# Output products of a first cross attention: three f32r terms in place of one fp32 product, with the folded weights computed over eight banks

## The edit

The weighed context `oT` is now split in two f32r halves, and so is `fold`. ScalarE's copies (`copy_oT`, and the fold's copies) write the high halves. VectorE gets a new step, `low_o`, once per quad between `mean_k` and `sum_q`, and in the setup sixteen subtractions for the low half of `fold`. `project_y` runs twelve f32r products per quad in place of four float32 ones. The fold products go over eight PSUM banks in place of two, and the high half of `Wq` is written by ScalarE in place of VectorE.

```diff
             def _(pe):
                 for h in range(H):
-                    if h >= 2:
-                        pe.wait_ge(fold_sb, h - 1)
-                    nc.tensor.matmul(bank[b_k + h % 2][:, 0:D], wvT2[:, h, :], wo2[:, h, :], start=True, stop=True).then_inc(folded, 1)
-                pe.wait_ge(fold_sb, H)
-                pe.wait_ge(wq_cut, 2 * NQ)
+                    if h >= 8:
+                        pe.wait_ge(fold_low, h - 7)
+                    nc.tensor.matmul(bank[h % 8][:, 0:D], wvT2[:, h, :], wo2[:, h, :], start=True, stop=True).then_inc(folded, 1)
+                pe.wait_ge(fold_low, H)
+                pe.wait_ge(wq_high, NQ)
+                pe.wait_ge(wq_cut, NQ)
 ...
                 def weigh(n, q):
-                    pe.wait_ge(o_sb, NQ * n + q)
+                    pe.wait_ge(o_low, NQ * n + q)
 ...
                 def project_y(n, q):
-                    pe.wait_ge(o_sb, NQ * n + q + 1)
-                    for h in range(QUAD):
-                        m = nc.tensor.matmul(b_y[:, 0:D], oT[:, q % 2, h, :], fold[:, QUAD * q + h, :],
-                                             start=(q == 0 and h == 0), stop=(q == NQ - 1 and h == QUAD - 1))
+                    pe.wait_ge(o_low, NQ * n + q + 1)
+                    terms = [(part, wt, h) for h in range(QUAD) for part, wt in ((o_hi, fold_hi), (o_hi, fold_lo), (o_lo, fold_hi))]
+                    for j, (part, wt, h) in enumerate(terms):
+                        m = nc.tensor.matmul(b_y[:, 0:D], part[:, q % 2, h, :], wt[:, QUAD * q + h, :],
+                                             start=(q == 0 and j == 0), stop=(q == NQ - 1 and j == len(terms) - 1))
                     m.then_inc(o_used, 1)
 ...
             def _(act):
                 for h in range(H):
+                    if h % 4 == 0:
+                        cols = slice(h // 4 * T4, (h // 4 + 1) * T4)
+                        nc.scalar.activation(wq_hi[:, :, cols], wq2[:, :, cols], ACT.Copy).then_inc(wq_high, 1)
                     act.wait_ge(folded, h + 1)
-                    nc.scalar.activation(fold[:, h, :], bank[b_k + h % 2][:, 0:D], ACT.Copy).then_inc(fold_sb, 1)
+                    nc.scalar.activation(fold_hi[:, h, :], bank[h % 8][:, 0:D], ACT.Copy).then_inc(fold_high, 1)
 ...
                 def copy_oT(n, q):
-                    nc.scalar.activation(oT[:, q % 2], bank_q[b_oT], ACT.Copy).then_inc(o_sb, 1)
+                    nc.scalar.activation(o_hi[:, q % 2], bank_q[b_oT], ACT.Copy).then_inc(o_high, 1)
 ...
             def _(dve):
-                for q in range(NQ):
-                    cols = slice(q * T4, (q + 1) * T4)
-                    nc.vector.tensor_copy(wq_hi[:, :, cols], wq2[:, :, cols]).then_inc(wq_cut, 1)
-                for q in range(NQ):
-                    cols = slice(q * T4, (q + 1) * T4)
-                    dve.wait_ge(wq_cut, q + 1)
-                    nc.vector.tensor_tensor(wq_lo[:, :, cols], wq2[:, :, cols], f32(wq_hi[:, :, cols]), ALU.subtract).then_inc(wq_cut, 1)
+                for h in range(H):
+                    if h % 4 == 0:
+                        cols = slice(h // 4 * T4, (h // 4 + 1) * T4)
+                        dve.wait_ge(wq_high, h // 4 + 1)
+                        nc.vector.tensor_tensor(wq_lo[:, :, cols], wq2[:, :, cols], f32(wq_hi[:, :, cols]), ALU.subtract).then_inc(wq_cut, 1)
+                    dve.wait_ge(fold_high, h + 1)
+                    nc.vector.tensor_tensor(fold_lo[:, h, :], bank[h % 8][:, 0:D], f32(fold_hi[:, h, :]), ALU.subtract).then_inc(fold_low, 1)
+
+                def low_o(n, q):
+                    wait_past(dve, o_used, NQ * n + q - 1)
+                    dve.wait_ge(o_high, NQ * n + q + 1)
+                    nc.vector.tensor_tensor(o_lo[:, q % 2], bank_q[b_oT], f32(o_hi[:, q % 2]), ALU.subtract).then_inc(o_low, 1)
 ...
                         run(0, mean_k)
+                        run(3, low_o)
                         run(0, sum_q)
```

More of the change, by code:

```diff
@@ L706, in stage2 @@
             f32 = lambda v: v.bitcast(F32)
-            fold = w(H * D, "p (h n) -> p h n", h=H)
+            fold_hi = nc.alloc_sbuf_tensor_at("fold2_high", [P, H * D], F32R, offset=work_at + 4 * (NWQ + NHS))[:, :].rearrange("p (h n) -> p h n", h=H)
+            w(H * D)
+            fold_lo = nc.alloc_sbuf_tensor_at("fold2_low", [P, H * D], F32R, offset=even_at + 4 * (NWQ + H * DH + H * CD))[:, :].rearrange("p (h n) -> p h n", h=H)
+            o_hi = nc.alloc_sbuf_tensor_at("o2_high", [P, 2 * T4], F32R, offset=work_at + 4 * (NWQ + NHS + H * D))[:, :].rearrange("p (s h t) -> p s h t", s=2, h=QUAD)
+            w(2 * T4)
+            o_lo = nc.alloc_sbuf_tensor_at("o2_low", [P, 2 * T4], F32R, offset=even_at + 4 * (NWQ + H * DH))[:, :].rearrange("p (s h t) -> p s h t", s=2, h=QUAD)
             pair = lambda: w(2 * T4, "p (s h t) -> p s h t", s=2, h=QUAD)
-            k_tok, q_tok, kT, qT, prob, probT, oT = (pair() for _ in range(7))
+            k_tok, q_tok, kT, qT, prob, probT = (pair() for _ in range(6))
             ctx_sb = w(CD)
@@ L724, in stage2 @@
             QSTEPS = 12
-            folded, fold_sb, setup = sem("folded"), sem("fold_sb"), sem("setup")
+            folded, fold_high, fold_low, setup = sem("folded"), sem("fold_high"), sem("fold_low"), sem("setup")
             ctx_in, ctxT_in = sem("ctx_in"), sem("ctxT_in")
@@ L732, in stage2 @@
             z_inv, p_norm, pT_ps, pT_sb = sem("z_inv"), sem("p_norm"), sem("pT"), sem("pT_sb")
-            o_ps, o_sb, o_used = sem("o"), sem("o_sb"), sem("o_used")
+            o_ps, o_high, o_low, o_used = sem("o"), sem("o_high"), sem("o_low"), sem("o_used")
+            wq_high = sem("wq_high")
             qs = sem("quant_step")
@@ L839, in _ @@
             def _(act):
+                wait_weights(act, 2)
                 for h in range(H):
+                    if h % 4 == 0:
+                        cols = slice(h // 4 * T4, (h // 4 + 1) * T4)
+                        nc.scalar.activation(wq_hi[:, :, cols], wq2[:, :, cols], ACT.Copy).then_inc(wq_high, 1)
                     act.wait_ge(folded, h + 1)
-                    nc.scalar.activation(fold[:, h, :], bank[b_k + h % 2][:, 0:D], ACT.Copy).then_inc(fold_sb, 1)
+                    nc.scalar.activation(fold_hi[:, h, :], bank[h % 8][:, 0:D], ACT.Copy).then_inc(fold_high, 1)
                 act.wait_ge(setup, 1)
```

## What the kernel has to compute

```python
q = rmsnorm((hidden_states @ Wq).reshape(B, Sq, H, D), gq)
k = rmsnorm((encoder_hidden_states @ Wk).reshape(B, Skv, H, D), gk)
v = (encoder_hidden_states @ Wv).reshape(B, Skv, H, D)
scores = jnp.einsum('bqhd,bkhd->bhqk', q, k) * scale
attn = jax.nn.softmax(scores, axis=-1)
out = jnp.einsum('bhqk,bkhd->bqhd', attn, v).reshape(B, Sq, H * D)
return out @ Wo
...
x = x + _L0_xattn_ref(_layernorm(x, axis=-1), ctx_1024, Wq, Wk, Wv, Wo, gq, gk)
```

## Baseline

| what | us |
|---|---|
| median of 3 runs | 1517.84 (1517.46 to 1523.59) |
| profiled execution, its own time | 1517.84 |
| its span in the trace | 1516.0 |
| TensorE busy over the span (matmul) | 1358.4 |
| VectorE busy | 1000.6 |
| ScalarE busy | 764.7 |
| GpSimd busy | 619.5 |
| `project_y` in this stage (L818, 512 records), busy | 121.2 |

### Profiler output for the unedited kernel

One profiled execution on the slowest core, in us unless ns is written; L12 is line 12 of the kernel. 1 busy time (PEld: TensorE's weight loads), 2 busy tenths in 40 slices (PEclk: granted clock), 3 DMA queues, 4 the chain that ended last, 5 costly groups with the idle time before them and its releaser, 6 DMA issues. The chain is left out here.

```text
span 1516.0 us, 26964 instructions
## 1 busy us (share of the span) xinstructions
PE 1358.4 (90%) x7718; PEld 1070.0 (71%) x7718; DVE 1000.6 (66%) x3330; ACT 764.7 (50%) x2218; POOL 619.5 (41%) x624
## 2 busy tenths in 40 slices
PE   5887899999999999799789997899999999876893
PEld 2564677777777777588567774788888888665782
DVE  4887688788878878668678884545545454562354
ACT  3343565665666565556377773655555555310220
POOL 4442566666656666245334442011212121107353
PEclk8999999999999999999899997999999999978896
DMA  7002000000000000100400000920000000002446
GB/s 265 11 0 87 4 7 5 3 7 4 3 5 5 3 5 4 44 0 1 140 1 2 1 2 15 306 76 1 15 1 15 1 1 1 1 4 103 143 155 211
DMA packets 55870, 62.93 MB, mean 42 GB/s; under 512 B 4704, under 2 KB 51168, under 8 KB 55264
## 3 DMA queue, kind: packets, MB, share of 16 engines
q1 hardware_dynamic: 51936, 51.21, 10.4%
q0 software_dynamic: 3840, 10.56, 1.9%
HBM read 49.10 MB, written 19.04 MB: 45 GB/s over the span
## 5 line engine op out<-in xcount | busy, mean ns | idle before, releaser
L909 DVE CUSTOM_DVE_ANT_0 work<-work 128x128 f32<-128x128 f32 x512 | 133.1, 313 | 57.6 <-ACT work L852 46.0
L1921 POOL TENSOR_TENSOR arena_odd<-arena_odd,work 128x512 f32<-128x512 f32 x64 | 66.5, 1040 | 246.4 <-DVE work L1876 246.4
L1806 ACT ACTIVATE arena_odd<-arena_odd,work 128x128 f32<-128x128 f32 x256 | 99.6, 390 | 117.6 <-DVE work L1867 117.6
L870 ACT ACTIVATE work<-bank,work 128x128 f32<-128x128 f32 x256 | 113.7, 454 | 54.2 <-DVE work L949 54.2
L1753 PE MATMUL bank<-work,arena_odd 128*128 128x256 f32 x512 | 121.2, 379 | 1.4 <-ACT arena_odd L1813 1.4
L818 PE MATMUL bank<-work 128*128 128x256 f32 x512 | 121.2, 380 | 0.7 <-ACT work L877 0.7
L777 PE MATMUL bank<-ident,work 128*128 128x128 f32 x768 | 105.7, 273 | 10.6 <-POOL work L1051 7.0
L1753 PEld LDWEIGHTS bank<-work,arena_odd 128*128 128x128 f32 x512 | 96.3, 189 | 17.4 <-ACT arena_odd L1813 2.7
L1720 PE MATMUL bank<-h_parts,fold_qk_parts 128*128 128x512 f32 x384 | 104.0, 407 | 3.9 <-DVE h_parts L1851 3.9
L771 PE MATMUL bank<-wq_high_and_h 128*128 128x512 f32 x256 | 105.2, 492 | 0.0
L1449 POOL TENSOR_TENSOR work<-work 128x512 f32<-128x512 f32 x64 | 67.8, 1081 | 90.8 <-DVE work L1484 90.8
(11 more groups left out here) (288 smaller groups left out, 3502.7 us busy)
## 6 DMA issues: line engine op xcount, KB each, us to landing
h_rows<-in_pad_rows SPq DMA_DIRECT2D x1, 6240.0 KB, 26.4
work<-h_rows SPq DMA_DIRECT2D x12, 520.0 KB, 3.7
x_resid<-in_x SPq DMA_DIRECT2D x4, 512.0 KB, 6.0
arena_even<-in_L_xattn_Wq SPq DMA_DIRECT2D x1, 2048.0 KB, 7.6
arena_even<-in_L_xattn_Wo SPq DMA_DIRECT2D x1, 2048.0 KB, 16.4
arena_odd<-in_L_ffn_w_gate_up SPq DMA_DIRECT2D x1, 2048.0 KB, 8.2
arena_odd<-in_wqT SPq DMA_DIRECT2D x1, 2048.0 KB, 8.4
arena_odd<-in_L_xattn_Wo SPq DMA_DIRECT2D x1, 2048.0 KB, 11.8
```

The costliest lines, as they stand in the source:

```text
L870: a = nc.scalar.activation(prob[:, q % 2, h, :], bank[b_S][:, h * P:h * P + P], ACT.Exp, bias=nmx[:, g:g + 1], scale=rq[:, g:g + 1], accum ...
L909: t = nc.vector.tensor_tensor_reduce(junk[:, h, :], v, v, 1.0, 0.0, ALU.mult, ALU.add, ssq[:, QUAD * q + h:QUAD * q + h + 1])
L1806: a = nc.scalar.activation(prob[:, u % 4, h, :], prob[:, u % 4, h, :], ACT.Exp, bias=nmx[:, u % 4, h:h + 1], accum_out=z[:, u % 4, h:h + 1])
```

## Expected

It took TensorE to set the quad's 7.05 us period, with a ScalarE-VectorE loop almost as long that low_o would lengthen. 1517.8 + 11.5 (loop) + 1 (setup) = 1530 us, range 1508 to 1542; TensorE's 18 us become waiting.

## Measured

Change in run time: +2.7%.

| | us |
|---|---|
| changed kernel, median of 4 runs | 1558.87 (1557.24 to 1562.88) |
| kernel before, beside it, median of 4 runs | 1517.65 (1515.99 to 1523.59) |
| ratio, with its 95% interval | 1.0268 (1.0233 to 1.0303) |
| span of the profiled execution, before and after | 1516.0 and 1558.4 |

The account below looks back on a forecast made before the run.

Parts of the forecast that it names:

- The direction, and that most of TensorE's saving would be lost: Main part of the stage: slower by 11.5 us, TensorE's 18 us become waiting; chance of slower by over 0.5% 0.65.
- a loop through ScalarE and VectorE: Copy of k, sum_k, mean_k, sum_q, maxima, copy_pT, negate, exps, copy_oT, next copy of k: closes in 7.05 us.
- So the 0.6 us of low_o eats both and leaves 0.16 us more per quad: VectorE, per quad: low_o uses up 0.34 us waiting before sum_q and 0.1 us for project_k; 0.18 us taken, 11.5 us slower.
- The second part of the same step: Loop's slack per quad: 0.34 us waiting for the copy of q, an estimated 0.1 us for project_k.
- the term of 1 us: Setup: ScalarE and VectorE have about as much to do as the fold took before; 1 us added.
- The way to the other side that was named: Loop has more slack than one quad shows, TensorE's 18 us come through: 1500 us; chance of faster by over 0.5% 0.15.
- TensorE's saving, 0.28 us per quad: project_y on TensorE: twelve f32r products take 1.61 us against 1.89 in float32; 18 us over 64 quads.

## Looking back

### Why the prediction was wrong

The main cause of the outcome is one step, `low_o`, and where it stands on VectorE. Without it the kernel took 1514.97 us, beside 1558.87 with it and 1517.65 before the change. With it kept, but moved ahead of `sum_k`, where VectorE was waiting anyway, the kernel took 1520.95 us. In VectorE's order between `mean_k` and `sum_q` it costs twice: it lengthens the loop that sets the pace, and it pushes the last operation of `sum_q` into a wide GpSimd operation under which it stands still. With the two kept apart by one more wait, 18.2 of the 41.6 us by which the main part of the stage is longer came back and 23.4 us stayed. The split is not sharp, as that wait also makes GpSimd's operation start later, which has a price of its own in the 23.4 us.

**The direction, and that most of TensorE's saving would be lost: right.** The prediction held that a loop through ScalarE and VectorE, from one copy of k to the next, is as long as TensorE's time per quad, so that TensorE's gain turns into waiting. With `project_y` in float32 again and the rest of the change kept, the kernel took 1562.77 us, no faster and, by its four runs, no clearly slower. Even with `low_o` gone, the f32r products brought 4.0 us of the forecast 18 in the main part.

**The step that failed, first: "So the 0.6 us of low_o eats both and leaves 0.16 us more per quad", with 0.18 us per quad, 11.5 us in all, in the sum.** This is the cost of the new subtraction per quad, less the waiting that it would fill. It took for granted that VectorE's and GpSimd's operations would meet as they did before, and took the durations of the sum of squares from the kernel before, 0.28 us an operation, as if they were a property of the operation. In the kernel after, 27 of 64 quads have one of them 0.8 to 0.9 us longer, because it starts as GpSimd's `norm_k` does, the wide operation that scales k. With `norm_k` made to wait for `sum_q`, and nothing else changed, the kernel took 1543.31 us. That is 15.6 us of the 28.9 by which the forecast missed. The rows to see it were there: in the kernel before, `norm_k` started at 421.79 and the last operation of `sum_q` at 421.60, so 0.6 us of delay for `sum_q` alone was enough to bring them together. The Trainium skill, page "SBUF — State Buffer", section "Who interferes with whom", states that a VectorE instruction with two SBUF inputs contends with a GpSimd instruction that reads SBUF, that the contention is an exclusive lock, and that the order of issue decides which of the two is blocked. The trace agrees: the sum of squares reads its source twice from SBUF and stood until 416.4 us, when `norm_k` ended at 416.3; the reductions and copies from PSUM ran under `norm_k` in 0.68 us; and in other quads in which the two begin within 10 ns, `norm_k` is the longer one (1.19 us beside its ordinary 1.04) and VectorE's keeps its 0.29 us:

```profile
424.05 1.19 POOL L1069 TENSOR_TENSOR work<-work 128x512 f32<-128x512 f32 x1
424.06 0.29 DVE L926 CUSTOM_DVE_ANT_0 work<-work 128x128 f32<-128x128 f32 x1
```

Which of the two comes first is finer than the starts in the trace can tell.

**The second part of the same step: the slack was read from one quad.** Taking the collision away leaves 23.4 us in the main part, 0.37 us per quad, twice the 0.18. The prediction subtracted, from 0.6 us, 0.34 us of waiting for the copy of q in every quad, and an estimated 0.1 us of waiting for `project_k`, the product that ScalarE copies k from. The whole trace before has the first wait in 34 of 64 quads, 10.1 us in all, and ScalarE's wait for `project_k` ahead of its copy of k in 8, 4.3 us in all:

```profile
DVE work L909 <- ACT work L858: 10.1, 34, 0.4
ACT work L852 <- PE bank L763: 4.3, 8, 2.5
```

That is 0.16 and 0.07 us per quad, and 0.6 less both is 0.37. That this meets the 0.37 measured is in part luck, as the measured figure holds `norm_k`'s later start too. The quads differ by their place in the group of four: with the collision away, the median time from a quad's copy of k to the next is 7.81, 7.03, 7.24 and 7.90 us where it was 7.25, 7.04, 7.03 and 7.38 before. The first and the last had almost no slack to give, 5 of the 34 waits; they lost 0.5 to 0.6 us each.

**The setup: the term of 1 us was too small, by how much is open.** It measured 3.1 us in the profiled execution. VectorE's twenty subtractions end at 148.6 us, and TensorE stands 3.0 us waiting for the last of them:

```profile
148.64 2.08 PE L770 MATMUL bank<-arena_even,work 128*128 128x512 f32 x2 [3.01 <-DVE fold_low L916]
```

TensorE's granted clock was 0.84 from 140 to 150 us and 0.74 from 150 to 160 us, beside 0.99 and 1.00 before, and its first two float32 projection records spanned 2.08 us beside 1.13. The four experiments kept the same setup, and in their profiled executions it took 13.3 to 14.8 us, 1.3 to 2.8 more than the 12.0 of before; the shortest had the clock at 1.00 and 0.83 in these stretches. So part of the 3.1 us goes with the clock of that execution; how much was not tried.

**The way to the other side that was named,** the saving of 18 us coming through (1500 us), did not come about even where `low_o` was gone (1514.97 us).

**TensorE's saving, 0.28 us per quad, was a little high:** where nothing waits, `project_y` went from 1.73 us (421.70 to 423.43) to 1.52 us (407.88 to 409.40), from its start to that of the next product, 0.21 us. It decided nothing here.

What the runs leave open: why the f32r products bring only 4.0 us without `low_o`, and not 18. That the loop through ScalarE and VectorE binds there is likely, as TensorE is busy only 107.13 of 110 us in that run, but which of its steps would have to move to set the rest free was not tried.

### What to carry to other kernels

When a change puts a step on an engine that isn't full, first find the loop that closes in one period, and ask where on that engine the waiting stands: with the same 0.69 us subtraction behind `mean_k` the changed kernel was 41 us slower than before, and with it ahead of `sum_k`, where VectorE was waiting anyway, 3 us. Slack is to be summed over all quads (34 of 64 had it), not read from one. And before a step is shifted by some 0.6 us, look at what GpSimd does at that moment: operations on VectorE with both inputs in SBUF can stand still for the whole of a wide GpSimd operation.

### What the runs showed of the hardware

- A VectorE operation of 0.28 us (128x128, both inputs from SBUF) lasted 1.18 us when it began 10 ns after a GpSimd tensor_tensor over 128x512. GpSimd's operation was then as long as ever (1.04 us). In other quads with the same 10 ns between the starts, VectorE's took 0.29 us and GpSimd's 1.19 us. VectorE's work from PSUM showed no such thing: the 128x512 reduction and copies took 0.67 to 0.69 us under GpSimd's wide operations, and `low_o`, with one PSUM and one SBUF input, 0.69 us in the 63 quads in which it ran under one (moved ahead of `sum_k`).
- A wait more made a kernel faster: holding a GpSimd step back by 0.4 us on average took 15.6 us off.
- VectorE busy for 96.23 of 110 us ran at the pace of the kernel before, and busy for 94.27 of 110 us it took 9% longer per quad (491.4 / 449.8): the busy share told nothing of which was the slow one.
